# Head attention with q and k in two float32r parts: projection inside the attention loop, row maxima turned on TensorE

## The chip, the cores and the metric

The kernel runs as one program on one core of a Trainium2 chip. The metric is the time of the program on the device in microseconds (us). TensorE multiplies matrices into PSUM banks of 512 float32 columns, VectorE (DVE) and ScalarE (ACT) read PSUM, GpSimd (POOL) works on SBUF, and SyncE (SP) issues DMAs.

## The reference

Four blocks follow each other on `x` of shape (8, 1024, 128): a 16-head attention, a gated MLP, a causal attention and a soft mixture of experts, each with a residual sum and a layer norm. The change touches the first one alone:

```python
Q = split_heads(x @ q_w.T)          # 16 heads of 8, over 1024 positions, 8 batches
K = split_heads(x @ k_w.T)
V = split_heads(x @ v_w.T)
# over 16 blocks of 64 keys, with a running maximum m:
scores = jnp.einsum('bhqd,bhkd->bhqk', Q, K_blk) * SCALE
m_new = jnp.maximum(m, scores.max(axis=-1, keepdims=True))
corr = jnp.exp(m - m_new)
exp_scores = jnp.exp(scores - m_new)
l_new = chunk_sum * corr + chunk_sum
out_new = out * corr + jnp.einsum('bhqk,bhkd->bhqd', exp_scores, V_blk)
```

The denominator `l` depends on the maximum of all blocks but the last and on the maximum of all, so the kernel keeps both for each row.

## The kernel before

Two blocks of code matter here. `project_qkv` runs first, over all eight batches: TensorE projects x to q, k and v in float32, and ScalarE, VectorE and GpSimd split each q and k into three bfloat16 parts (`parts`). SyncE stores the parts to DRAM (`q_scr`, `k_scr`). From there `load_stacks` builds, for each group of four heads, stacks of 72 rows a head in which every part of q meets every part of k (`q_st`, `k_st`; with zero rows up to 96).

`head_attention` then runs over 64 units: 8 batches, 4 groups of four heads, 2 halves of 512 queries. Each engine has its own instruction stream, and the order of the work is the order in which it is written. For a unit, TensorE does in each of eight tiles of 128 keys:

- four `score_tile` matmuls (L508), one a head: keys by 512 queries into the next bank of a ring of three (`ring`). Three more rows of the stacks (96 to 98) add the negated row maximum, in three bfloat16 parts; ones stand against them in `k_st`.
- two `max_pair`s (L499), for the unit after the next: 128 queries by 1024 keys into `max_ps`, two matmuls; VectorE reduces them (`max_tile`, L412).
- `values` (L520): the four exponentials of the tile before times the values, into four 32-partition strips of `acc`.

ScalarE takes the exponential of each score (L479). The ring's order is a list, `TURNS`: scores, one turn "o" (the transposed output, L528) and one turn "n" (the transposed negated maxima, L533), padded to a multiple of three. `wait_bank` makes each turn wait until the turn three places earlier has been read. `values` of the tile before stands ahead of the score of head 3. The negated maxima go from GpSimd (`negate_max`) through TensorE (`turn_neg`), ScalarE (`copy_neg`), and two DMAs by way of DRAM (`load_bias`) into the q stack; a unit's first score waits for them.

## Time and profile before

| what | value |
|---|---|
| median of 3 runs | 2889.41 us (2887.18 to 2898.65) |
| span of the profiled execution | 2885.8 us |
| TensorE busy | 2658.6 us, 92% |
| VectorE busy | 1865.3 us, 65% |
| ScalarE busy | 1595.6 us, 55% |
| GpSimd busy | 340.3 us, 12% |

The span runs from the first to the last instruction of the one execution that was profiled; its own time is this span and what lies around it, and the fastest of the timed runs is 1.4 us above the span. Busy shares are averages over all four blocks and over stages with different limits. Matmuls are pipelined, so a high share of TensorE doesn't say that it is at its peak.

### The profile page before, as it was taken

Reading aid. Unit: us, or ns where it says so; the run is one execution under the profiler, and the core shown is the slowest. Engines: PE = TensorE matmul, PEld = TensorE weight load, DVE = VectorE, ACT = ScalarE, POOL = GpSimd, SP = SyncE. Lnnn points to the kernel's source line nnn. Section 1 sums busy time; section 2 is a strip of 40 time slices with the busy share of each in tenths; the row PEclk is TensorE's granted clock in tenths of the full one; section 3 lists DMA queues with packets and bytes.
Section 4 is the critical chain, followed back from the end, with each engine's and each line's share of the span. In section 5 each row is a group of like instructions: output and inputs, shape, how many; then the busy total and the mean of one; then the engine's idle time right before and its main releaser. Section 6 shows DMA issues by size and latency. Waiting matters only on the chain. (4 is left out here: it accounts for less than half of the span.)

```text
span 2885.8 us, 43003 instructions
## 1 busy us (share of the span) xinstructions
PE 2658.6 (92%) x13064; PEld 1137.8 (39%) x13064; DVE 1865.3 (65%) x3056; ACT 1595.6 (55%) x3035; POOL 340.3 (12%) x714
## 2 busy tenths in 40 slices
PE   6799999999999999999999979999999989885776
PEld 3123233232232332332332225455555547663665
DVE  4688888788787887887888812233222227776676
ACT  4277777677676776776777752323322224443443
POOL 3400000000000000000000000111001000003332
PEclk8699999999999999999999989999999989997998
DMA  7701011101001010111110000000000000000001
GB/s 237 230 18 42 18 35 26 33 21 42 19 18 42 19 42 19 35 26 31 23 42 19 2 15 8 8 7 7 4 7 4 0 0 1 0 1 1 15 15 29
DMA packets 61448, 83.82 MB, mean 29 GB/s; under 512 B 9680, under 2 KB 29008, under 8 KB 61264
## 3 DMA queue, kind: packets, MB, share of 16 engines
q1 hardware_dynamic: 54800, 73.62, 10.1%
q10 hardware_dynamic: 6464, 7.81, 0.8%
q8 instruction: 108, 1.77, 0.3%
q14 instruction: 76, 0.62, 0.1%
HBM read 55.45 MB, written 25.95 MB: 28 GB/s over the span
## 5 line engine op out<-in xcount | busy, mean ns | idle before, releaser
L412 DVE TENSOR_REDUCE blk_max<-max_ps 128x16 f32<-128x1024 f32 x1024 | 1205.1, 1218 | 269.7 <-PE max_ps L499 269.4
L479 ACT ACTIVATE prob<-bank 128x512 f32<-128x512 f32 x2048 | 1128.9, 596 | 436.8 <-PE bank L508 415.9
L508 PE MATMUL bank<-X,k_stack 99*128 99x512 bf16 x2048 | 720.1, 387 | 36.8 <-issue 27.1
L499 PE MATMUL max_ps<-k_stack,X 96*128 96x512 bf16 x2048 | 631.5, 390 | 15.7 <-PEq L80 11.1
L520 PE MATMUL bank<-prob,v_pad 128*32 128x512 f32 x4096 | 550.6, 610 | 0.7 <-ACT prob L479 0.7
L508 PEld LDWEIGHTS bank<-X,k_stack 99*128 99x128 bf16 x2048 | 167.5, 97 | 679.0 <-ACT prob L479 536.0
L499 PEld LDWEIGHTS max_ps<-k_stack,X 96*128 96x128 bf16 x2048 | 200.6, 99 | 242.2 <-DVE blk_max L412 31.6
L761 DVE SCALAR_TENSOR_TENSOR gated<-ring,w_s,silu 128x512 f32<-128x512 f32 x64 | 46.9, 749 | 342.7 <-ACT silu L824 256.8
L813 ACT ACTIVATE hid<-ring,w_g 128x512 f32<-128x512 f32 x128 | 88.0, 687 | 301.8 <-PE ring L890 301.7
L890 PE MATMUL ring<-gated,w_h 128*128 128x512 f32 x512 | 224.9, 592 | 0.0
L890 PE MATMUL ring<-hid,w_h 128*128 128x512 f32 x512 | 224.8, 592 | 0.0
L520 PEld LDWEIGHTS bank<-prob,v_pad 128*32 128x32 f32 x4096 | 80.8, 108 | 216.9 <-ACT prob L479 129.1
L890 PEld LDWEIGHTS ring<-hid,w_h 128*128 128x128 f32 x512 | 96.1, 190 | 115.3 <-issue 115.3
L890 PEld LDWEIGHTS ring<-gated,w_h 128*128 128x128 f32 x512 | 95.0, 190 | 108.1 <-issue 107.9
L874 PE MATMUL ring<-x1T,w_w 128*128 128x512 f32 x256 | 116.8, 600 | 0.7 <-ACT x1T L809 0.7
L353 POOL TENSOR_TENSOR v_pad<-v_in,zeros 128x256 f32<-128x256 f32 x32 | 23.1, 723 | 768.9 <-PE bank L520 580.6
L1024 ACT ACTIVATE pT<-turned 128x512 f32<-128x512 f32 (+2 forms) x96 | 43.6, 489 | 124.7 <-PE turned L1147 124.7
L1157 PE MATMUL outp<-xov,pT 128*128 128x128 f32 x576 | 77.9, 281 | 16.4 <-DVE pre_d L1069 9.0
L824 ACT ACTIVATE silu<-ring,w_s 128x512 f32<-128x512 f32 x64 | 42.4, 685 | 87.7 <-PE ring L874 86.5
L369 POOL TENSOR_TENSOR m_first<-first_max,zeros 128x16 f32 (+1 forms) x64 | 14.5, 226 | 641.9 <-DVE row_max L422 641.9
L1157 PEld LDWEIGHTS outp<-xov,pT 128*128 128x128 f32 x576 | 71.4, 193 | 31.2 <-issue 20.1
L427 DVE COPY oT<-bank 128x512 f32<-128x512 f32 x64 | 43.6, 681 | 49.0 <-PE bank L520 49.0
(186 smaller groups left out, 2316.8 us busy)
## 6 DMA issues: line engine op xcount, KB each, us to landing
X<-q_scr SPq DMA_DIRECT2D x96, 192.0 KB
k_stack<-k_scr SPq DMA_DIRECT2D x96, 192.0 KB
k_scr<-o_raw SPq DMA_DIRECT2D x40, 256.0 KB, 4.7
q_scr<-o_raw SPq DMA_DIRECT2D x24, 256.0 KB, 4.0
v_scr<-o_raw SPq DMA_DIRECT2D x8, 512.0 KB, 5.4
v_in<-v_scr SPq DMA_DIRECT2D x8, 512.0 KB, 7.5
x_in<-in_x SPq DMA_DIRECT2D x16, 256.0 KB, 2.8
out<-fin SPq DMA_DIRECT2D x8, 512.0 KB, 3.2
```

What stands on the lines that cost most here:

```text
L412: dve.tensor_reduce(blk_max[:, u % 2, s, :], max_ps[s % 2][:, :].rearrange("p (n k) -> p n k", k=KBLK), AX_X, ALU.max).then_inc(max_taken, 1)
L427: dve.tensor_copy(oT[:, :], acc[:, :]).then_inc(acc_copied, 1)
L479: act.activation(prob[:, t % 2, h, :], ring[bank_of(("s", t * G + h))][:, :], ACT.Exp, scale=SCALE0).then_inc(exp_done, 1)
L499: mm = pe.matmul(max_ps[s % 2][:, k * CH:(k + 1) * CH], q_st[g][0:AROWS, h, q0:q0 + P], k_st[g][0:AROWS, h, k * CH:(k + 1) * CH], start=Tr ...
L508: pe.matmul(ring[bank_of(turn)][:, :], k_st[g][0:BROWS, h, t * P:(t + 1) * P], q_st[g][0:BROWS, h, half * CH:(half + 1) * CH], start=True, ...
L520: mm = pe.matmul(acc[32 * h:32 * h + 32, :], v_pad[g % 2][:, t, h, :], prob[:, t % 2, h, :], start=(t == 0), stop=(t == NT - 1))
L761: dve.scalar_tensor_tensor(gated[:, m, :], ring[(2 * m + 1) % 4][:, :], scales["s2"][:, m:m + 1], silu[:, m % 2, :], ALU.mult, ALU.mult).t ...
L813: act.activation(dst[:, m, :], ring[n % 4][:, :], ACT.Gelu, scale=scale[:, m:m + 1]).then_inc(gelu_done, 1)
L874: pe.matmul(ring[(2 * m + o) % 4][:, :], w[:, m * P:(m + 1) * P], x1T[:, :], start=True, stop=True).then_inc(ab_done, 1)
L890: mm = pe.matmul(ring[n % 4][:, :], w[:, k, m * P:(m + 1) * P], src[:, k, :], start=(k == 0), stop=(k == MC - 1))
L1024: act.activation(pT[i % 2][:, p * QT:p * QT + n, :].rearrange("p a b -> p (a b)"), turned[k % 2][:, 0:n * P], ACT.Copy).then_inc(turn_copi ...
L1157: mm = pe.matmul(outp[:, 0:D], pT[i % 2][:, j, :], xov[par][:, j, :], start=(j == 0), stop=(j == i))
```

## The change

`project_qkv` is gone. `head_attention` projects the first batch at its start, and each further batch in six pieces (`project`, turns "p" of the ring) within units 1, 2 and 5 of the batch before; ScalarE copies a piece (`copy_piece`) and GpSimd splits q and k (`split_piece`; VectorE for the first batch). A part is now float32r instead of bfloat16, and two parts are kept instead of three, so that a head's products fill 32 rows: q high, q low, q high, q low against k high, k high, k low, k low. A stack holds four heads on 4 x 32 rows.

`score_tile` is two matmuls on the head's 32 rows: `minus` times the turned maxima, then k times q added to it. `max_pair` is two matmuls of two heads on neighbouring 32-row groups with 512 keys each. `split_max`, `turn_max` and `copy_max` bring the maxima to `maxT` in two parts with four transposes and one copy; `load_bias` with its DMAs is gone. The maxima run one and a half units ahead (`LEAD`) instead of two. The weights of the later blocks are loaded from SyncE's queue instead of ScalarE's.

```diff
--- before.py
+++ after.py
...
-BF16 = mybir.dt.bfloat16
+F32R = mybir.dt.float32r
...
-def project_qkv(nc, xT, wqT, wkT, wvT, q_scr, k_scr, v_scr, q_st, k_st, stack_loaded, parts, v_sb, qk_written, v_written):
...
+        TILES = G * QT
+        LEAD = TILES // 2
+        NBLK = 1 + NKB // 2
+        PIECES = 6
...
+        stage = [sb(f"stage_{n}", [P, 2, S], F32R) for n in "qk"]
+        q_st = [sb(f"q_stack{g}", [P, S], F32R) for g in range(NG)]
+        k_st = [sb(f"k_stack{g}", [P, S], F32R) for g in range(NG)]
...
+        max_parts = sb("max_parts", [P, QT, P])
+        maxT = [sb(f"maxT{i}", [P, CH], F32R) for i in range(2)]
+        minus = sb("minus", [P, P], F32R)
...
-        for t in range(NT):
-            TURNS += [("s", t * G + h) for h in range(G)]
-            TURNS += {2: [("o", 0)], 4: [("n", 0)], 5: [None], 7: [None]}.get(t, [])
+        for tile in range(NT):
+            TURNS += [("s", tile * G + h) for h in range(G)]
+            TURNS += {1: [("p", 0)], 2: [("o", 0)], 5: [("n", 0)], 6: [("p", 1)]}.get(tile, [])
+        def piece_of(u, i):
+            return {1: i, 2: 2 + i, 5: 4 + i}.get(u)
...
-            def load_bias(unit, u):
-
-                g, half = u % UNITS // 2, u % 2
-                sp.wait_ge(neg_copied, unit + 1)
-                sp.dma_start(nm_scr[half, :, :], negT[:, :]).then_inc(neg_written, 16)
-                sp.wait_ge(neg_written, unit * 16 + 16)
-                sp.dma_start(q_st[g][AROWS:BROWS, :, half * CH:(half + 1) * CH],
-                             nm_scr[half, :, :].rearrange("(i h q) p -> i h (q p)", i=NB, h=G)
-                             ).then_inc(bias_loaded, 16)
...
+            def load_x(n):
+                wait(sp, projected, n * PIECES)
+                sp.dma_start(xt[:, :], t["xT"][:, bass.ds(n * S, S)]).then_inc(x_loaded, 16)
+
+            def store_q(n):
+                sp.wait_ge(part_lo, n * 2 + 1)
+                sp.dma_start(q_scr[n].rearrange("p (r a) s -> p r (a s)", r=2),
+                             stage[0][:, :, :].bitcast(F32).rearrange("p a s -> p (a s)").unsqueeze(1).to_broadcast([P, 2, 2 * S])
+                             ).then_inc(q_stored, 16)
+
+            def store_k(n):
+                sp.wait_ge(part_lo, n * 2 + 2)
+                sp.dma_start(k_scr[n], stage[1][:, :, :].bitcast(F32)).then_inc(k_stored, 16)
+
+            def load_stacks(n, g):
+                rows = slice(g * G * HD, (g + 1) * G * HD)
+                sp.wait_ge(q_stored, n * 16 + 16)
+                sp.wait_ge(k_stored, n * 16 + 16)
+                sp.dma_start(q_st[g][:, :].bitcast(F32), q_scr[n, rows, :, :].rearrange("p j s -> (p j) s")
+                             ).then_inc(stack_loaded[g], 16)
+                sp.dma_start(k_st[g][:, :].bitcast(F32),
+                             k_scr[n, rows, :, :].rearrange("p a s -> (p a) s").unsqueeze(1).to_broadcast([2 * G * HD, 2, S])
...
+                    if u == 0 and not last:
+                        load_x(b + 1)
+                    if u == 2 and not last:
+                        store_q(b + 1)
+                    if u == 3 and not last:
+                        store_k(b + 1)
...
+            def split_piece(n, o):
+
+                pool.wait_ge(piece_copied, n * PIECES + (2 * o + 2))
+                wait(pool, (q_stored, k_stored)[o], n * 16)
+                pool.tensor_tensor(stage[o][:, 0, :], raw[:, o, :], zeros[:, 0, 0, 0:1].to_broadcast([P, S]),
+                                   ALU.add).then_inc(part_hi, 1)
+                pool.wait_ge(part_hi, n * 2 + (o + 1))
+                pool.tensor_tensor(stage[o][:, 1, :], raw[:, o, :], stage[o][:, 0, :].bitcast(F32),
+                                   ALU.subtract).then_inc(part_lo, 1)
...
+            def split_max(unit, tile0, u):
+
+                g = u % UNITS // 2
+                halves = max_parts[:, :, :].rearrange("p q (h c) -> p h q c", h=G)
+                flat = zeros[:, 0, :, 0:QT]
+                wait(pool, max_turned, unit)
+                pool.wait_ge(max_done, unit + 1)
+                pool.tensor_tensor(halves[:, :, :, 0].bitcast(F32R), row_max[:, u % 2, :, :], flat, ALU.add).then_inc(max_hi, 1)
+                pool.wait_ge(max_hi, unit + 1)
+                pool.tensor_tensor(halves[:, :, :, 1], row_max[:, u % 2, :, :], halves[:, :, :, 0], ALU.subtract).then_inc(max_split, 1)
+                pool.tensor_tensor(m_diff[:, bass.ds(tile0, QT), g * G:(g + 1) * G].rearrange("p q h -> p h q"),
+                                   first_max[:, u % 2, :, :], row_max[:, u % 2, :, :], ALU.subtract).then_inc(diff_kept, 1)
...
+                pair, q, half = s // (2 * QT), s // 2 % QT, s % 2
+                heads = slice(2 * pair, 2 * pair + 2)
+                dve.wait_ge(max_scored, unit * TILES + (s + 1))
+                if half == 0:
+                    dve.tensor_reduce(blk_max[:, u % 2, heads, q, 0], max_ps[half][:, :].rearrange("p (e k) -> p e k", e=2),
+                                      AX_X, ALU.max).then_inc(max_taken, 1)
+                else:
+                    dve.tensor_reduce(blk_max[:, u % 2, heads, q, 1:NBLK],
+                                      max_ps[half][:, :].rearrange("p (e n k) -> p e n k", e=2, k=KBLK),
+                                      AX_X, ALU.max).then_inc(max_taken, 1)
...
-            for u in range(2):
-                for s in range(G * QT):
-                    max_tile(u, u, s)
-                if u == 0:
-                    row_maxima(0, 0)
+            for s in range(TILES):
+                max_tile(0, 0, s)
+            row_maxima(0, 0)
+            for s in range(LEAD):
+                max_tile(1, 1, s)
+                    for i in range(TILES):
+                        ahead, s = 1 + (i + LEAD) // TILES, (i + LEAD) % TILES
+                        if not (last and u + ahead >= UNITS):
+                            max_tile(unit + ahead, u + ahead, s)
+                            if s == TILES - 1:
+                                row_maxima(unit + ahead, u + ahead)
...
+            def copy_piece(n, j, src):
+
+                act.wait_ge(projected, n * PIECES + (j + 1))
+                c = j % 2
+                if j < 4:
+                    wait(act, part_lo, n * 2 - 2 + j // 2 + 1)
+                    act.activation(raw[:, j // 2, c * CH:(c + 1) * CH], src, ACT.Copy).then_inc(piece_copied, 1)
+                else:
+                    wait(act, v_padded, n * NG)
+                    act.activation(v_in[:, c * QT:(c + 1) * QT, :].rearrange("p a b -> p (a b)"), src,
+                                   ACT.Copy).then_inc(piece_copied, 1)
...
-            def copy_neg(unit):
-
-                act.wait_ge(neg_turned, unit + 1)
-                wait(act, neg_written, unit * 16)
-                act.activation(negT[:, :], ring16[bank_of(("n", 0))][0:NB * G * QT, 0:P], ACT.Copy).then_inc(neg_copied, 1)
...
+            def copy_max(unit, u):
+
+                act.wait_ge(max_turned, unit + 1)
+                act.activation(maxT[u % 2][:, :], ring[bank_of(("n", 0))][:, :], ACT.Copy).then_inc(max_copied, 1)
...
+            def project(n, j, dst):
+
+                c = j % 2
+                if j == 0:
+                    pe.wait_ge(x_loaded, n * 16 + 16)
+                if j < 4:
+                    mm = pe.matmul(dst, w[j // 2][:, :], xt[:, c * CH:(c + 1) * CH], start=True, stop=True)
+                else:
+                    for i in range(QT):
+                        mm = pe.matmul(dst[:, i * D:(i + 1) * D], xt[:, (c * QT + i) * P:(c * QT + i + 1) * P], w[2][:, :],
+                                       start=True, stop=True)
+                mm.then_inc(projected, 1)
...
-                for k in range(2):
-                    mm = pe.matmul(max_ps[s % 2][:, k * CH:(k + 1) * CH], q_st[g][0:AROWS, h, q0:q0 + P],
-                                   k_st[g][0:AROWS, h, k * CH:(k + 1) * CH], start=True, stop=True)
+                for e in range(2):
+                    rows = slice((2 * pair + e) * 32, (2 * pair + e + 1) * 32)
+                    mm = pe.matmul(max_ps[half][:, e * CH:(e + 1) * CH], q_st[g][rows, q0:q0 + P],
+                                   k_st[g][rows, half * CH:(half + 1) * CH], start=True, stop=True)
...
-                pe.matmul(ring[bank_of(turn)][:, :], k_st[g][0:BROWS, h, t * P:(t + 1) * P],
-                          q_st[g][0:BROWS, h, half * CH:(half + 1) * CH], start=True, stop=True).then_inc(scored, 1)
+                rows = slice(h * 32, (h + 1) * 32)
+                wait_bank(turn, b, u, last)
+                dst = ring[bank_of(turn)][:, :]
+                pe.matmul(dst, minus[rows, :], maxT[part][rows, :], start=True, stop=False)
+                pe.matmul(dst, k_st[g][rows, tile * P:(tile + 1) * P], q_st[g][rows, part * CH:(part + 1) * CH],
+                          start=False, stop=True).then_inc(scored, 1)
...
-            def turn_neg(unit):
-                pe.wait_ge(neg_done, unit + 1)
-                pe.transpose(ring16[bank_of(("n", 0))][:, 0:P], neg_parts[:, :, :].rearrange("p i n -> p (i n)"),
-                             ident16[:, :]).then_inc(neg_turned, 1)
+            def turn_max(unit):
+                pe.wait_ge(max_split, unit + 1)
+                bank = ring[bank_of(("n", 0))]
+                for q in range(QT):
+                    mm = pe.transpose(bank[:, q * P:(q + 1) * P], max_parts[:, q, :], ident[:, :])
+                mm.then_inc(max_turned, 1)
...
+            pe.wait_ge(w_loaded, 3 * 16)
+            for j in range(4):
+                project(0, j, max_ps[j // 2][:, j % 2 * CH:(j % 2 + 1) * CH])
+            for j in range(4, PIECES):
+                project(0, j, ring[j % 2][:, :])
+            pe.wait_ge(piece_copied, PIECES)
+            for s in range(TILES):
+                max_pair(0, 0, 0, s)
+            for s in range(LEAD):
+                max_pair(0, 1, 1, s)
+            turn_max(0)
...
+                                i = 2 * tile + h
+                                ahead, s = 1 + (i + LEAD) // TILES, (i + LEAD) % TILES
+                                if not (last and u + ahead >= UNITS):
+                                    max_pair(b + (u + ahead) // UNITS, unit + ahead, u + ahead, s)
...
+                        if tile == 5 and not (last and u == UNITS - 1):
+                            wait_bank(("n", 0), b, u, last)
+                            turn_max(unit + 1)
+                        if tile in (1, 6) and piece_of(u, tile // 6) is not None and not last:
+                            wait_bank(("p", tile // 6), b, u, last)
+                            project(b + 1, piece_of(u, tile // 6), ring[bank_of(("p", tile // 6))][:, :])
...
```

Three places show what this makes of TensorE's order. The first is an ordinary tile in the first batch, from one `values` group (L520) to the next. Before: the score of head 3, then heads 0, 1 and 2 of the next tile with the two maximum pairs between them (`bank` is the ring, `bank3` is `acc`).

```order
L520 MATMUL bank3<-prob,v_pad0 32x512 x4
L508 MATMUL bank1<-X,k_stack0 128x512
L508 MATMUL bank2<-X,k_stack0 128x512
L499 MATMUL max_ps0<-k_stack1,X 128x512 x2
L508 MATMUL bank0<-X,k_stack0 128x512
L499 MATMUL max_ps1<-k_stack1,X 128x512 x2
L508 MATMUL bank1<-X,k_stack0 128x512
L520 MATMUL bank3<-prob,v_pad0 32x512 x4
```

Now, at a tile of the same kind (L403 is the product with the maxima, L404 k times q, L392 the maximum pair, L416 `values`):

```order
L416 MATMUL bank3<-prob,v_pad0 32x512 x4
L403 MATMUL bank0<-maxT0,minus 128x512
L404 MATMUL bank0<-q_stack0,k_stack0 128x512
L403 MATMUL bank1<-maxT0,minus 128x512
L404 MATMUL bank1<-q_stack0,k_stack0 128x512
L392 MATMUL max_ps0<-k_stack1,q_stack1 128x512 x2
L403 MATMUL bank2<-maxT0,minus 128x512
L404 MATMUL bank2<-q_stack0,k_stack0 128x512
L392 MATMUL max_ps1<-k_stack1,q_stack1 128x512 x2
L403 MATMUL bank0<-maxT0,minus 128x512
L404 MATMUL bank0<-q_stack0,k_stack0 128x512
L416 MATMUL bank3<-prob,v_pad0 32x512 x4
```

Each score has become two rows on one bank, so twelve matmuls of 512 columns stand between two `values` groups where eight stood. In both, the last score before `values` goes to the bank of the first score behind the `values` before.

The second place is the turn of the maxima. Before, one transpose (L533) stands between two scores:

```order
L520 MATMUL bank3<-prob,v_pad0 32x512 x4
L508 MATMUL bank2<-X,k_stack0 128x512
L533 MATMUL bank0<-ident16,neg_parts 128x128
L508 MATMUL bank1<-X,k_stack0 128x512
L499 MATMUL max_ps0<-k_stack1,X 128x512 x2
```

Now four float32 transposes (L431) stand there, a tile later:

```order
L416 MATMUL bank3<-prob,v_pad0 32x512 x4
L403 MATMUL bank1<-maxT0,minus 128x512
L404 MATMUL bank1<-q_stack0,k_stack0 128x512
L431 MATMUL bank2<-ident,max_parts 128x128 x4
L403 MATMUL bank0<-maxT0,minus 128x512
L404 MATMUL bank0<-q_stack0,k_stack0 128x512
L392 MATMUL max_ps0<-k_stack1,q_stack1 128x512 x2
L403 MATMUL bank1<-maxT0,minus 128x512
```

The turned maxima take a whole bank, and the next score on that bank waits for ScalarE's copy of it.

The third place is a projection piece (L375), which before stood in the block ahead of the attention, and now between the scores of two tiles:

```order
L416 MATMUL bank3<-prob,v_pad0 32x512 x4
L403 MATMUL bank1<-maxT1,minus 128x512
L404 MATMUL bank1<-q_stack0,k_stack0 128x512
L375 MATMUL bank2<-X,w_q 128x512
L403 MATMUL bank0<-maxT1,minus 128x512
L404 MATMUL bank0<-q_stack0,k_stack0 128x512
```

The piece takes a turn of the ring, so that the score two turns behind the next one waits for its copy.

## Rows read from the trace of the kernel before

**Rows 1.** The first line of the page.
```profile
span 2885.8 us, 43003 instructions
```

**Rows 2.** One line each, L479 and L412: durations in ns (min/median/max), first and last start.
```profile
L479 ACT ACTIVATE prob<-bank x2048: 581/597/616, 137.9 to 1695.7; 128x512 f32<-128x512 f32 x187
L412 DVE TENSOR_REDUCE blk_max<-max_ps x1024: 1209/1215/1226, 97.1 to 1654.6; 128x16 f32<-128x1024 f32 x171
```

**Rows 3.** Timeline of one round: start us, us, engine, line, operation.
```profile
1013.01 1.06 PE L520 MATMUL bank<-prob,v_pad 128*32 128x512 f32 x8
1014.01 0.60 PE L508 MATMUL bank<-X,k_stack 99*128 99x512 bf16 x2
1014.43 2.33 ACT L479 ACTIVATE prob<-bank 128x512 f32<-128x512 f32 x4 [0.72 <-PE bank L508]
1014.45 0.60 PE L499 MATMUL max_ps<-k_stack,X 96*128 96x512 bf16 x2
1015.08 0.10 PEld L508 LDWEIGHTS bank<-X,k_stack 99*128 99x128 bf16 x1 [0.53 <-ACT prob L479]
1015.09 0.39 PE L508 MATMUL bank<-X,k_stack 99*128 99x512 bf16 x1
1015.31 0.60 PE L499 MATMUL max_ps<-k_stack,X 96*128 96x512 bf16 x2
1015.75 0.38 PE L508 MATMUL bank<-X,k_stack 99*128 99x512 bf16 x1
1016.06 0.64 PE L520 MATMUL bank<-prob,v_pad 128*32 128x512 f32 x4
```

**Rows 4.** Timeline of the last unit, `values` alone.
```profile
1689.31 1.07 PE L520 MATMUL bank<-prob,v_pad 128*32 128x512 f32 x8
1691.92 1.06 PE L520 MATMUL bank<-prob,v_pad 128*32 128x512 f32 x8
1694.32 1.06 PE L520 MATMUL bank<-prob,v_pad 128*32 128x512 f32 x8
```

**Rows 5.** Timeline of VectorE: the accumulator's copy, once a unit, at the end.
```profile
1611.30 0.68 DVE L427 COPY oT<-bank 128x512 f32<-128x512 f32 x1
1635.07 0.68 DVE L427 COPY oT<-bank 128x512 f32<-128x512 f32 x1
1657.98 0.69 DVE L427 COPY oT<-bank 128x512 f32<-128x512 f32 x1 [1.32 <-PE bank L520]
1678.02 0.69 DVE L427 COPY oT<-bank 128x512 f32<-128x512 f32 x1 [19.35 <-PE bank L520]
1697.53 0.69 DVE L427 COPY oT<-bank 128x512 f32<-128x512 f32 x1 [18.81 <-PE bank L520]
```

**Rows 6.** Timeline of the projection's first microseconds.
```profile
6.72 2.04 PE L213 MATMUL proj_q<-xt,w_q 128*128 128x512 f32 x2 [6.72 <-DMA xt<-in_xT]
10.86 0.69 DVE L162 TENSOR_TENSOR rest<-proj_q,o_raw 128x512 f32<-128x512 f32 x1
```

**Rows 7.** Windows: stretch, busy us by engine, granted clock, DMA share, GB/s.
```profile
97.00:137.30 40.30, 31.72 (x65) 4.37 (x63) 36.96 (x33) 0.27 (x1) 18.23 (x19) 0.50 0.84 240
```

**Rows 8.** Timeline of the MLP: fp32 matmuls of 512 columns and their weight loads.
```profile
1739.35 0.19 PEld L890 LDWEIGHTS ring<-hid,w_h 128*128 128x128 f32 x1 [0.24 <-issue]
1739.77 2.74 PE L890 MATMUL ring<-hid,w_h 128*128 128x512 f32 x6
1739.78 0.19 PEld L890 LDWEIGHTS ring<-hid,w_h 128*128 128x128 f32 x1 [0.24 <-issue]
```

**Rows 9.** Timeline of a steady unit: transposes and the maxima's copy.
```profile
1005.07 0.60 PE L528 MATMUL bank<-ident,oT 128*128 128x128 f32 x4
1005.51 0.38 PE L508 MATMUL bank<-X,k_stack 99*128 99x512 bf16 x1
1011.88 0.26 ACT L465 ACTIVATE negT<-bank 48x128 bf16<-48x128 bf16 x1
```

**Rows 10.** Timeline of TensorE at the start of a batch.
```profile
524.98 0.60 PE L508 MATMUL bank<-X,k_stack 99*128 99x512 bf16 x1 [6.15 <-issue]
```

More of the change, by code:

```diff
@@ L28 @@
 NKB = S // KBLK
[L29 to L32 removed]
+QT = CH // P
 UNITS = 2 * NG
@@ L283, in head_attention @@
[L283 to L288 removed]
+        x_loaded, w_loaded = sem("x_loaded"), sem("w_loaded")
+        projected, piece_copied = sem("projected"), sem("piece_copied")
@@ L322, in batch @@
+            for tile, src in zip(w, (t["wqT"], t["wkT"], t["wvT"])):
+                sp.dma_start(tile[:, :], src).then_inc(w_loaded, 16)
+            load_x(0)
+            store_q(0)
+            store_k(0)
+            load_stacks(0, 0)
+            load_stacks(0, 1)
+            for dst, src, done in loads:
+                sp.dma_start(dst, src).then_inc(done, 16)
             def batch(b, first, last):
@@ L513, in values @@
+            def values(b, unit, u, tile):
                 g = u % UNITS // 2
-                if t == 0:
+                if tile == 0:
                     wait(pe, acc_copied, unit)
@@ L544, in batch @@
                     unit = b * UNITS + u
-                    ahead = not (last and u >= UNITS - 2)
-                    for t in range(NT):
-                        if t == 0:
-                            pe.wait_ge(bias_loaded, unit * 16 + 16)
+                    pe.wait_ge(max_copied, unit + 1)
+                    for tile in range(NT):
                         for h in range(G):
                             if h == G - 1:
-                                if t > 0:
-                                    values(b, unit, u, t - 1)
+                                if tile > 0:
+                                    values(b, unit, u, tile - 1)
```

437 lines of the change are left out of this document (115 added, 322 removed).

## The prediction

> **What bounds the kernel now.** I read the page first: the profiled execution spans 2885.8 us [rows 1], and the three runs have a median of 2889.41, so I add 3.6 us to a sum on the span. The exponentials' line then gives the stages: scores and exponentials run from 137.9 to 1695.7 us, the maxima start at 97.1 [rows 2], and what stands before that is the projection with its stores. The change touches these two stages only; the 1190 us behind them stay.
>
> In the long stage I read one stretch between two `values` groups, which I call a round; a unit has eight. In [rows 3] a round is the `values` group at 1013.01 (32-column matmuls), the first score 1.00 us later, two maximum pairs and the scores between them, the last score at 1015.75 and the next `values` 0.31 later. Matmuls of 512 bf16 columns follow each other every 0.22 us. Back to back a round needs 1.00 + 7 x 0.22 + 0.31 = 2.85.
>
> But TensorE isn't the whole story. [Rows 3] also show a chain: score for head 3 at 1014.01; its exponential 0.42 later, at 1014.43; 0.66 after that (1015.09) the score that waits for its bank. The ring has three banks, so a score waits for the exponential three turns back, and each round one score waits for the exponential of head 3 issued just behind `values`: head 2's in four rounds of a unit, head 1's in the other four (this follows from `TURNS`). If it is head 2's, the chain is 1.00 + 0.42 + 0.66 + 0.31 = 2.39; if head 1's, one score more, 2.61. The last units, which have no maximum pairs, show just that: `values` at 1689.31, 1691.92 and 1694.32, so 2.61 and 2.40 [rows 4]. With pairs, head 2's rounds are streaming-bound (2.85) and head 1's are chain plus one score and one pair, 2.39 + 3 x 0.22 = 3.05, as the round in [rows 3]. Four of each make 23.6; the trace has 23.77 between the copies of two steady units (1611.30, 1635.07) [rows 5]. So chain and stream are near each other, and cutting the stream alone buys little. VectorE's 16 reductions of 1.22 a unit [rows 2] are 19.5, below both.
>
> **The change part by part.**
>
> *Front.* Projecting all batches goes; one batch is projected, split and stored, and the maxima lead by 24 tiles instead of 32. First projection matmul at 6.7 now [rows 6]; I take 8, for the load is twice as large. Two q pieces are four instructions of about 1 us each at the start (2.04 for two), then a copy; split: two VectorE passes over 1024 columns, 0.69 per 512 [rows 6], so 2.8: q ready at 15.6, k at 19.7. Stores of 2 MB and 1 MB at the 240 GB/s of the stretch before the first score [rows 7] take 12.5, with an allowance of 2 us to land: 30. Stacks of group 0, 1 MB, 4.2 + 2: 36.4. Turning the maxima comes after the 24th pair, which needs 22 reductions and the row maxima: 22 x 1.2, an allowance of 1.2 for the row maxima and their splits, 1.2 for turn and copy: 28.8, so the first score about 66 instead of 137.3 (0.6 before the first exponential). **-71 us**; with stores at half or twice that rate 80 and 58, so -57 to -79.
>
> *Matmul cost.* A float32r matmul stands nowhere in the trace. In the order of instructions it is one instruction of 512 columns. Below: the bf16 matmul's 0.22. Above: one fp32 instruction, whose weight loads follow each other every 0.43 [rows 8]. I take 0.22: fp32 needs two instructions for its parts (0.86 altogether, four times bf16), float32r one with one part.
>
> *Overlap.* A score is now two matmuls on the same 32 rows (the maxima's, then k times q), a pair two matmuls on neighbouring 32 rows; twelve matmuls a round instead of eight. Whether matmuls on different 32-row groups run side by side isn't shown. On the column side it is: eight `values` instructions of 512 columns over four 32-column groups take 1.00 us to the next matmul [rows 3], where eight fp32 instructions one after another would take 3.4 [rows 8]. So between full overlap and none I take full, as nearest.
>
> *Round with overlap.* In-order starts, same rows one after another: head 3's two at 1.00 and 1.22; head 0's at 1.22 and 1.44; then pairs and head 1 fit before head 2 is due. But the chain grows by two matmuls: head 3's score is only done by its second matmul, and the waiting score's second matmul stands ahead of the next `values`. Head 2's rounds: 2.39 + 2 x 0.22 = **2.83**. Head 1's rounds: its first matmul at 1.00 + 0.22 + 0.42 + 0.66 = 2.30, second 2.52, the pair beside it, head 2's at 2.74 (rows still held by the pair, or start order) and 2.96, `values` at **3.27**. By the new `TURNS` head 1 waits in the rounds behind tiles 1, 2, 5 and 6. Four of each: 24.40.
>
> *Turns.* Four transposes are spaced 0.11 [rows 9]; around them I charge the change between 32-row and full matmuls like that around `values` (0.31 - 0.22 = 0.09 in, 1.00 - 0.86 = 0.14 out). The turned output then delays head 0's matmul to 2.12, nearly hidden under the 2.30: +0.04. The turned maxima (tile 5, where pair and heads 0 and 1 share rows, so they queue): 2.12, 2.34, 2.56, 2.78, 3.00, 3.21, 3.43, then 0.31: 3.74, **+0.47**; ScalarE's longer copy (0.60 by the exponential's 512 columns, for 0.26 [rows 9]) ends at 2.78 and stays hidden. Unit: 24.91, +1.14. Over 62 units +71. The last unit and a half have no pairs and are chain alone (head 1's rounds 3.05): about 24.3 and 23.5 against 20.04 and 19.51 [rows 5], +8.
>
> *Projection pieces.* 42 of them, each 0.86 on TensorE, waited for by head 2's turn through the piece's copy: behind tile 1 the round comes to 3.79 (+0.52), behind tile 6 4.17 (+0.90). 21 x 1.42 = **+30**.
>
> *Costing nothing:* q's and k's splits move to GpSimd's queue ahead of `split_max`, which comes due two rounds later at the earliest. SP now waits in `store_q` and `store_k`, and the stack loads queue behind, but those are needed two units on; the weights' loads move from ScalarE's queue to SP's, behind the first stacks, and are needed at the stage's end. The bias's two DMAs vanish, but no steady unit waited for them. The stall at a batch's start (6.15, for nothing the profile shows [rows 10]) I keep. Reductions keep their size, and 23.77 - 19.5 - 0.68 for the accumulator's copy [rows 5] leaves VectorE over 3 us a unit for the row maxima; were that cover gone, each of its late microseconds would be one a unit, 64 in all.
>
> Sum: 2885.8 - 71 + 71 + 8 + 30 = 2924; with 3.6, **2927 us**, +1.3%.
>
> **Weighed against the Trainium skill.** On overlap, the Trainium skill (TensorE: Matmul & The Clock Gate, Part 3) states that matmuls on distinct 32-row groups run at once and gives 3.07 times for four; no row here shows it. By it twelve matmuls would take some four slots (an estimate), and the chain would still decide, so the sum is the same; it lowers only the chance of no overlap. The same part says that a weight load overlaps matmuls in flight only where the row group differs. The rows here disagree for full matmuls: loads of 0.19 run while the matmul before streams [rows 8].
>
> **Rivals.**
> - *No overlap of row groups* (or float32r at 0.43). Twelve starts: 1.00 + 11 x 0.22 + 0.31 = 3.73 a round; each turn 0.44 of transposes and each piece 0.86, both with 0.23 for the change of shape, about +0.69 and +1.10. Unit 31.2: 62 x 7.45 + 12 + 46 = +520, 2885.8 + 449 + 3.6 = 3338. For it: 32-row overlap isn't shown; against it: the column groups'. 0.17.
> - *Second matmul's weights aren't hidden.* Both matmuls of a score sit on the same rows; if the second's load (0.19, [rows 8]) waits for the first, the chain grows by 2 x 0.19 a round: 512 x 0.38 = +195, 3122; with half of it 3025. Against it stands the load row above. The sentence of the Trainium skill (TensorE: Matmul & The Clock Gate, Part 3) on row groups would have it so. 0.13.
> - *Faster: a cheap change of shape.* If leaving and entering 32-row matmuls costs nothing, `values` to score is 0.86 rather than 1.00 and score to `values` 0.22 rather than 0.31: 0.23 x 512 = -118, 2809; half of it 2868. It decides from 0.07 a round (38 us: no change); 0.10 brings 0.5% below. For it: fewer rows to pass; against it: the columns that cause both gaps stay. 0.18.
> - *The forecast*, 2927, own range 2880 to 2980 (front -57 to -79, shape changes 0.05 a round either way): 0.52.
>
> **How the numbers follow.** A measurement of this kernel can tell about 0.5% from no change. Faster by that means below 2875: the cheap change of shape, and a little of the forecast's low end, 0.22. Within it (2875 to 2904): the forecast's lower part, 0.15. Slower: the rest, 0.63. The range leaves out no overlap (0.17) and the last few hundredths of the fast end: 2815 to 3130.
>
> **What would show it.** Right: first exponential near 66 us; steady units near 24.9 between the copies of the accumulator; the score's first matmul waiting for the exponential, ScalarE still idle some 0.7 us a round for TensorE; TensorE's busy share lower than now. Wrong: score starts 0.22 apart throughout with no two in flight (no overlap); the two matmuls of a score 0.4 apart (weights, or the rate); `values` to score well under 1.00 (change of shape); a unit start waiting for stacks or for the turned maxima, or a round waiting for VectorE, which I hold to be free.

## The result and the profile after

The change made the kernel slower: 3002.70 and 3019.92 us against a median of 2888.3, a ratio of 1.0429 (95% interval 1.0381 to 1.0478). Two further executions took 4296.46 and 6168.27 us, at mean granted clocks of 0.574 and 1.0; no trace of them was kept, and they are left out of the ratio. I had forecast 2927 and a range to 3130: the sign held, the size was a third of what came.

The page of the changed kernel, its span, its busy times and the granted clock in 40 slices; then two lines of the views by source line (durations in ns, first and last start):

```profile
span 3000.9 us, 46128 instructions
PE 2749.5 (92%) x15304; PEld 1360.1 (45%) x15304; DVE 1828.3 (61%) x3018; ACT 1582.9 (53%) x3003; POOL 299.4 (10%) x449
PEclk6899999999997999997999998999999998997998
...
L331 ACT ACTIVATE prob<-bank x2048: 591/597/620, 59.8 to 1816.3; 128x512 f32<-128x512 f32 x187
L261 DVE COPY oT<-bank x64: 679/681/692, 101.5 to 1818.0; 128x512 f32<-128x512 f32 x64
```

The exponentials start at 59.8 instead of 137.9 [rows 2], which gives 78; the last one starts at 1816.3 instead of 1695.7. So the stage between takes 1756.5 us instead of 1557.8, 199 more, and what stands behind it 1184.6 instead of 1190.1. TensorE's busy share is the same 92%, and ScalarE still waits for it.

The timeline of one plain round, from one `values` to the next (start us, us, engine, line, operation):

```profile
1005.37 1.06 PE L416 MATMUL bank<-prob,v_pad 128*32 128x512 f32 x8
1006.37 0.51 PE L403 MATMUL bank<-maxT,minus 32*128 32x512 f32 x2
1006.38 0.49 PE L392 MATMUL max_ps<-k_stack,q_stack 32*128 32x512 f32 x1
1006.38 0.50 PE L403 MATMUL bank<-maxT,minus 32*128 32x512 f32 x1
1006.70 0.40 PE L404 MATMUL bank<-q_stack,k_stack 32*128 32x512 f32 x2
1007.12 1.57 ACT L331 ACTIVATE prob<-bank 128x512 f32<-128x512 f32 x3 [0.99 <-PE bank L404]
1007.77 0.18 PEld L403 LDWEIGHTS bank<-maxT,minus 32*128 32x128 f32 x1 [0.66 <-ACT prob L331]
1007.77 0.49 PE L403 MATMUL bank<-maxT,minus 32*128 32x512 f32 x1 [0.23 <-ACT prob L331]
1007.88 0.18 PEld L404 LDWEIGHTS bank<-q_stack,k_stack 32*128 32x128 f32 x1
1008.11 0.39 PE L404 MATMUL bank<-q_stack,k_stack 32*128 32x512 f32 x1
1008.43 0.64 PE L416 MATMUL bank<-prob,v_pad 128*32 128x512 f32 x4
```

Two things are to be seen. Matmuls of different 32-row groups do start together: several stand at 1006.37 and 1006.38, where before they followed each other 0.22 apart [rows 3]. And the chain is the one the forecast named, but longer: `values` to head 3's first matmul 1.00, to its second 0.33, exponential 0.42 later, 0.65 to the score that waits, 0.34 to its second matmul, 0.32 to the next `values`: 3.06, where I had 2.83. The last unit, which has no maximum pairs, shows the same 3.07, so it is the chain and not the queue of matmuls:

```profile
1805.29 1.07 PE L416 MATMUL bank<-prob,v_pad 128*32 128x512 f32 x8
1808.36 1.07 PE L416 MATMUL bank<-prob,v_pad 128*32 128x512 f32 x8
```

The accumulator's copy, once a unit: around a unit without pieces in the loop, then around one in the last batch.

```profile
1060.20 0.68 DVE L261 COPY oT<-bank 128x512 f32<-128x512 f32 x1
1086.24 0.68 DVE L261 COPY oT<-bank 128x512 f32<-128x512 f32 x1
...
1638.83 0.68 DVE L261 COPY oT<-bank 128x512 f32<-128x512 f32 x1
1664.72 0.68 DVE L261 COPY oT<-bank 128x512 f32<-128x512 f32 x1
```

That is 26.04 and 25.89 instead of 23.77 [rows 5]; units with two pieces take 27.6.

One thing I had not looked for: at the loop's edge at 933 us TensorE's granted clock falls to its lower level (1.2 GHz of 2.4), and stays there for some 38 us. It does so once more at the edge at 1380, for 44 us. At the loop's five edges TensorE stands still for 3.10, 3.06, 2.24, 1.64 and 2.03 us; behind the two longest the clock was at its lower level for under 4 us, so the length of the gap alone doesn't decide it. The windows (stretch and its length; busy us and instructions of TensorE, its weight loads, VectorE, ScalarE and GpSimd; granted clock, DMA share, GB/s):

```profile
920.00:932.00 12.00, 11.44 (x80) 5.07 (x81) 9.46 (x11) 8.30 (x16) 0.64 (x3) 1.00 0.00 1
932.00:944.00 12.00, 9.76 (x48) 3.73 (x40) 6.54 (x6) 5.11 (x10) 0.73 (x1) 0.63 0.02 4
944.00:956.00 12.00, 11.74 (x48) 4.51 (x44) 4.81 (x4) 4.66 (x9) 0.00 (x0) 0.50 0.01 1
956.00:968.00 12.00, 12.00 (x50) 4.96 (x46) 5.19 (x6) 4.94 (x9) 0.64 (x3) 0.50 0.00 0
968.00:980.00 12.00, 11.22 (x70) 4.69 (x68) 8.07 (x8) 6.95 (x14) 0.00 (x0) 0.81 0.01 1
```

### The profile page after: what moved, and what is told of

It is laid out like the page before. It is cut to its first block and busy times, and to the rows that moved or that the text cites. A ratio compares the mean times of both kernels' runs of the same rounds, so it can differ in the third digit from the quotient of the medians.

```text
span 3000.9 us, 46128 instructions
## 1 busy us (share of the span) xinstructions
PE 2749.5 (92%) x15304; PEld 1360.1 (45%) x15304; DVE 1828.3 (61%) x3018; ACT 1582.9 (53%) x3003; POOL 299.4 (10%) x449
## 5 line engine op out<-in xcount | busy, mean ns | idle before, releaser
L331 ACT ACTIVATE prob<-bank 128x512 f32<-128x512 f32 x2048 | 1086.6, 600 | 564.8 <-PE bank L404 558.3
L242 DVE TENSOR_REDUCE blk_max<-max_ps 128x2 f32<-128x1024 f32 x512 | 627.6, 1226 | 467.0 <-PE max_ps L392 456.8
L403 PE MATMUL bank<-maxT,minus 32*128 32x512 f32 x2048 | 689.3, 494 | 79.8 <-ACT prob L331 62.2
L392 PE MATMUL max_ps<-k_stack,q_stack 32*128 32x512 f32 x2048 | 638.9, 468 | 26.1 <-DMA k_stack<-k_scr 13.7
L245 DVE TENSOR_REDUCE blk_max<-max_ps 128x16 f32<-128x1024 f32 x512 | 623.0, 1217 | 8.7 <-PE max_ps L392 7.4
L403 PEld LDWEIGHTS bank<-maxT,minus 32*128 32x128 f32 x2048 | 286.1, 187 | 713.0 <-ACT prob L331 623.8
L404 PE MATMUL bank<-q_stack,k_stack 32*128 32x512 f32 x2048 | 567.8, 400 | 0.0
L416 PE MATMUL bank<-prob,v_pad 128*32 128x512 f32 x4096 | 566.5, 626 | 0.7 <-ACT prob L331 0.7
L392 PEld LDWEIGHTS max_ps<-k_stack,q_stack 32*128 32x128 f32 x2048 | 283.7, 191 | 111.1 <-DVE blk_max L245 66.9
L404 PEld LDWEIGHTS bank<-q_stack,k_stack 32*128 32x128 f32 x2048 | 299.8, 191 | 3.1
L416 PEld LDWEIGHTS bank<-prob,v_pad 128*32 128x32 f32 x4096 | 81.6, 109 | 193.7 <-ACT prob L331 131.6
```

Of the source, the lines that this page charges most:

```text
L242: dve.tensor_reduce(blk_max[:, u % 2, heads, q, 0], max_ps[half][:, :].rearrange("p (e k) -> p e k", e=2), AX_X, ALU.max).then_inc(max_tak ...
L245: dve.tensor_reduce(blk_max[:, u % 2, heads, q, 1:NBLK], max_ps[half][:, :].rearrange("p (e n k) -> p e n k", e=2, k=KBLK), AX_X, ALU.max) ...
L331: act.activation(prob[:, tile % 2, h, :], ring[bank_of(("s", tile * G + h))][:, :], ACT.Exp, scale=SCALE0).then_inc(exp_done, 1)
L392: mm = pe.matmul(max_ps[half][:, e * CH:(e + 1) * CH], q_st[g][rows, q0:q0 + P], k_st[g][rows, half * CH:(half + 1) * CH], start=True, sto ...
L403: pe.matmul(dst, minus[rows, :], maxT[part][rows, :], start=True, stop=False)
L404: pe.matmul(dst, k_st[g][rows, tile * P:(tile + 1) * P], q_st[g][rows, part * CH:(part + 1) * CH], start=False, stop=True).then_inc(scored, 1)
```

## The experiments

My theory (A below) was that the chain decides and that each score's second matmul costs what stands between the two, 0.33 to 0.34. The rivals were that a part of it is the longer load of four-byte weights (B), that weights on the same rows aren't hidden, and that the clock is to blame.

**One matmul a score.**

```diff
-                pe.matmul(dst, minus[rows, :], maxT[part][rows, :], start=True, stop=False)
-                pe.matmul(dst, k_st[g]..., q_st[g]..., start=False, stop=True)
+                pe.matmul(dst, k_st[g]..., q_st[g]..., start=True, stop=True)
```

> The matmul that subtracts the maxima is left out, so a score is one float32r matmul and the exponentials are those of unsubtracted scores. Theory A (the chain of head 3's exponential holds two extra matmuls, each of which costs the 0.33 to 0.34 us that stand between the two of a score): a plain round of 3.06 falls by 0.67 to 2.39, and a unit without pieces from 26.0 to 21 or a little more, where VectorE's 19.5 of reductions and 0.7 of copy begin to show; span 2690 to 2730. Theory B (0.11 of each 0.34 is the longer load of four-byte weights that stands before any float32r matmul that waited, 0.22 is the second matmul): a round falls by 0.45 to 2.61, a unit to 22.4, span about 2770. Rival (rounds are set by how many matmuls TensorE starts, wherever they stand): four starts of 0.22 fewer a round would be 2.2, with VectorE then the bound at 20.5 a unit.

Measured: span 3006.6, no gain, but for a reason none of the three foresaw. First a round at full clock, then the accumulator's copies at half clock (a unit with pieces) and at full:

```profile
1608.38 1.07 PE L415 MATMUL bank<-prob,v_pad 128*32 128x512 f32 x8
1609.38 0.49 PE L403 MATMUL bank<-q_stack,k_stack 32*128 32x512 f32 x2
1609.90 1.57 ACT L331 ACTIVATE prob<-bank 128x512 f32<-128x512 f32 x3 [0.57 <-PE bank L403]
1610.56 0.50 PE L403 MATMUL bank<-q_stack,k_stack 32*128 32x512 f32 x1 [0.22 <-ACT prob L331]
1610.98 0.64 PE L415 MATMUL bank<-prob,v_pad 128*32 128x512 f32 x4
...
894.39 0.69 DVE L261 COPY oT<-bank 128x512 f32<-128x512 f32 x1 [0.59 <-PE bank L415]
933.40 0.69 DVE L261 COPY oT<-bank 128x512 f32<-128x512 f32 x1 [0.59 <-PE bank L415]
...
1657.28 0.68 DVE L261 COPY oT<-bank 128x512 f32<-128x512 f32 x1
1679.64 0.68 DVE L261 COPY oT<-bank 128x512 f32<-128x512 f32 x1
```

At full clock the round is 2.60 and the unit 22.36: theory B (2.61 and 22.4), and faster than before. One bf16 score in the kernel before took 0.42 to its exponential and 0.31 to `values` [rows 3]; one float32r score takes 0.52 and 0.42. So 0.10 to 0.11 a score is the load of four-byte weights that stands open behind a wait, and the second matmul costs 0.23. The rate of the matmul isn't it: a float32r matmul whose load ran ahead takes 0.39 in the changed kernel (1008.11), one behind a wait 0.49 (1007.77), while bf16 takes 0.38 to 0.39 either way [rows 3]. But the mean granted clock was 0.852 for 0.952, and in the stretches at 0.50 a unit takes 35.7, or 39.01 with pieces.

**All heads on the same 32 rows.** Every `rows` became `slice(0, 32)`, in scores and pairs; the four heads of a group all compute head 0.

> All heads and all maximum pairs read rows 0 to 31 of the stacks, so the four heads of a group all compute head 0; the number of matmuls, copies and exponentials is the same. Theory (matmuls on different groups of 32 rows run side by side, and that hides five or six of the twelve of a round): now they queue at 0.22 to 0.34 each, a round is 3.7 to 5.0, a unit 30 to 40, span 3250 to 3900. Rival (no real overlap; the starts that are 0.01 us apart are only records): rounds stay at 3.06 and the span near 3000. It also shows the spacing of many float32r matmuls on the same rows in a queue: 0.22 if only the first load of a chain is exposed, 0.34 if every load is.

Measured: span 5217.8, and the whole stage at a clock of 0.50. A round from `values` to `values` with two matmuls of its queue on the same rows, and the window:

```profile
1498.01 1.94 PE L416 MATMUL bank<-prob,v_pad 128*32 128x512 f32 x8
...
1500.89 0.62 PE L403 MATMUL bank<-maxT,minus 32*128 32x512 f32 x1
1501.32 0.62 PE L404 MATMUL bank<-q_stack,k_stack 32*128 32x512 f32 x1
...
1505.29 1.94 PE L416 MATMUL bank<-prob,v_pad 128*32 128x512 f32 x8
...
100.00:3000.00 2900.00, 2900.00 (x7915) 1542.64 (x7914) 959.88 (x878) 946.24 (x1609) 97.55 (x185) 0.50 0.05 17
```

The changed kernel's own stretch at half clock:

```profile
937.89 1.94 PE L416 MATMUL bank<-prob,v_pad 128*32 128x512 f32 x8
942.81 1.94 PE L416 MATMUL bank<-prob,v_pad 128*32 128x512 f32 x8
```

The overlap is real: without it a round is 7.28 at this clock, against 4.92 with it. And matmuls that queue on the same rows start 0.43 apart at half clock, and 0.23 at full (503.12 to 503.35 in the kernel below whose scores are issued three times): their loads are hidden, so the second rival falls. The Trainium skill (TensorE: Matmul & The Clock Gate, Part 3) states that a load overlaps running matmuls only on different row groups; these rows disagree with it.

**The first matmul of head 3 ahead of `values`.**

```diff
...
+                if h < G - 1:
+                    minus_max(b, u, tile, h, last)
...
+                                minus_max(b, u, tile, h, last)
                                 if tile > 0:
                                     values(b, unit, u, tile - 1)
```

> Only the first matmul of head 3's score (minus by the turned maxima) moves ahead of the values group; the same matmuls, the same result. Chain theory: after values head 3's score needs one matmul instead of two, 1.00 instead of 1.33 to the matmul that ends it; but the early one waits for its bank, for head 0's exponential of the same tile, about 0.5 after head 3's, so values comes some 0.17 later: round 2.90, unit 24.7, span about 2920. If that bank is free earlier than I think, up to 2.73 a round and 2830. Rival (the number of matmuls and of changes of shape decides, not their place on the chain): a change of shape or of rows more stands ahead of values and nothing is gained: 3000 or a little more.

Measured: 3048 to 3133 in four runs, at full clock a unit of 26.3 and a plain round of 3.09:

```profile
693.72 1.07 PE L423 MATMUL bank<-prob,v_pad 128*32 128x512 f32 x8
694.72 0.50 PE L411 MATMUL bank<-q_stack,k_stack 32*128 32x512 f32 x1
...
695.90 0.50 PE L401 MATMUL bank<-maxT,minus 32*128 32x512 f32 x1
696.24 0.38 PE L411 MATMUL bank<-q_stack,k_stack 32*128 32x512 f32 x1
696.39 0.50 PE L401 MATMUL bank<-maxT,minus 32*128 32x512 f32 x1
696.81 0.64 PE L423 MATMUL bank<-prob,v_pad 128*32 128x512 f32 x4
```

A miss for my number. The early matmul starts 0.49 behind head 2's first one, for it waits for head 0's exponential; but `values` then comes 0.25 later and not 0.17, and head 3's remaining matmul, now first behind `values`, shows its own load. What it saves is 0.23, so nothing is gained; longer stretches at half clock make the rest.

**No pieces in the loop.** `piece_of` returns `None`, and all batches attend over the first batch's q, k and v; the splits and stores of the further batches go too.

> The loop's projection pieces with their copies, splits and stores are left out, so all batches attend over the first batch's q, k and v. Pieces theory: 21 units of 27.6 become 26.0, and nothing else changes: span some 35 us shorter, 2966, if the granted clock stays as it was. Clock theory: the pieces are the only full matmuls of 512 columns in the loop; without them the stretches at half clock behind a batch's start (37 and 44 us in the changed kernel's profile, each worth 13 to 16 us) grow, as they did to 215 us in the kernel with one matmul a score, and the span is 3000 or more with a lower clock.

Measured: span 2991.6. Every steady unit is 26.0, so the pieces cost 21 x 1.65 = 35. Only 9 us of it show in the span: the stretches at half clock grew, as the clock theory said (units of 42.55, 38.94 and 42.55 behind two batch starts), and the mean granted clock fell to 0.940, though the span stayed under its 3000.

**Folding the maxima into the score.** Every fourth of a head's 32 rows held q low times k low. It now holds minus one in k and zero in q, and VectorE adds q to the turned maxima.

```diff
+                dve.tensor_tensor(maxT[part][:, :], ring[bank_of(("n", 0))][:, :],
+                                  q_st[g][:, part * CH:(part + 1) * CH].bitcast(F32), ALU.add).then_inc(max_copied, 1)
...
-                pe.matmul(dst, minus[rows, :], maxT[part][rows, :], start=True, stop=False)
-                pe.matmul(dst, k_st[g]..., q_st[g]..., start=False, stop=True)
+                pe.matmul(dst, k_st[g]..., maxT[part][rows, :], start=True, stop=True)
```

> The lo x lo row of each dimension (one row in four of a head's 32) carries the maxima instead: minus one in k's stack, zero in q's, and VectorE adds q's rows to the turned maxima, so a score is one float32r matmul with the maxima subtracted in it. Chain theory: as for the kernel without that matmul, rounds of 2.39 to 2.61, but VectorE now has 19.5 of reductions, 0.7 for the accumulator, 0.7 for the new sum and about 0.5 of row maxima, 21.4 a unit, and is the bound or next to it: unit 21.5 to 23, front some 4 us longer for k's second stored megabyte, span 2690 to 2790, faster than both kernels. Rival (the matmuls' number doesn't matter, float32r's waits do): unit near 26, span near 3000.

Measured: 3025 to 3284 in six runs, at mean clocks of 0.85 to 0.75. Units are 22.45 at full clock, as expected, and 35.65 at half.

**A filler of 128 rows**, one or two a round in the folded kernel, one in the changed kernel.

```diff
+                if s % 2 in FILL:
+                    pe.matmul(max_ps[half][:, CH:2 * CH], q_st[g][:, q0:q0 + P], k_st[g][:, half * CH:(half + 1) * CH],
+                              start=True, stop=True)
```

> The folded kernel with one matmul more a round: a float32r matmul of all 128 rows and 512 columns into the bank that the first maximum pair of the tile then overwrites, its result used by nobody. At full clock the folded kernel's units took 22.45 us, at half clock 35.7, and it was at half for most of the stage. Clock theory (the granted clock falls where TensorE's work is sparse 32-row matmuls and stays where it has full ones): the clock stays at full for more of the stage, units 22.5 to 23.5, span 2750 to 2850. Rival (the clock falls at the idle gap of the loop's edges and comes back by chance, whatever runs between): stretches at half clock as before, span above 3000. Rival two (the filler delays the chain by its 0.34 in every round): full clock but 25 a unit, 2900.

> As the one before, with the filler ahead of both maximum pairs of a tile, two a round. Clock theory: full clock throughout; TensorE then has 1.00 for values, eight 32-row matmuls and two full ones, so rounds are 2.7 to 3.0 and units 23 to 24.5: 2790 to 2890, above the one-filler kernel if that one already holds the clock, and below it if it does not.

> The changed kernel itself with one filler a round ahead of the tile's first maximum pair. Clock theory: the two stretches at half clock inside the loop (29 us lost) go, and the filler hides in the 0.4 to 0.7 that TensorE waits each round for the exponential: about 2970, and every timed run alike. If the filler delays head 2's score by 0.2 to 0.3 in each round, 0.25 x 512 = 128 us more: 3100.

Measured: 3525 to 4011, 3659 to 4218, and 4594 to 4598 (1.592 times the kernel before, 1.5896 to 1.5944). All three worse, and the last one at a clock of 0.50 for the whole stage though TensorE was busy throughout. The filler's neighbours in the folded kernel, at full clock, and the window of the changed kernel with it:

```profile
2016.63 0.50 PE L413 MATMUL bank<-maxT,k_stack 32*128 32x512 f32 x2
2017.06 0.50 PE L398 MATMUL max_ps<-k_stack,q_stack 128*128 128x512 f32 x1
2017.49 0.50 PE L402 MATMUL max_ps<-k_stack,q_stack 32*128 32x512 f32 x2
```

```profile
100.00:3000.00 2900.00, 2898.88 (x9831) 1143.05 (x9829) 1120.35 (x1044) 1067.05 (x1908) 114.52 (x220) 0.50 0.06 19
```

A full matmul between 32-row ones starts 0.43 from its neighbour on either side, where 32-row matmuls on the same rows follow each other in 0.22 to 0.23. Why the clock stayed at the lower level with it I could not settle.

**Batches written out** instead of the loop over batches 1 to 6, in the changed kernel, in the folded one (there also one fp32 matmul behind each of the front's maximum pairs) and in the kernel before.

```diff
-            with eng.Fori(1, B - 1) as b:
+            for b in range(1, B - 1):
```

> The changed kernel with the attention's batches written out instead of a loop over batches 1 to 6; the same instructions otherwise. Loop-edge theory (the 2.2 us gap at the loop's edge is what lets TensorE's clock fall in this kernel, whose 32-row matmuls then leave it at half for 37 and 44 us): no gap, no fall behind the start, units of 25.9 and 27.6 throughout, span about 60 less, 2940, and the timed runs alike. Rival (the clock falls by itself in this work): stretches at half clock in places that are no batch's start, span near 3000 or above. The chain theory wants the 3.06 of a plain round unchanged either way: still slower than the kernel before.

> The folded kernel (one float32r matmul a score) with the batches written out, and with one full fp32 matmul behind each maximum pair of the front, into the accumulator's bank that is not yet used, so that TensorE starts its first unit at full clock. Loop-edge theory: full clock nearly throughout, units 22.45 and 24.2, 64 x 22.45 + 21 x 1.75 + 63 of front + 1185 behind: 2720 to 2760, faster than both kernels. Rival (32-row work alone lets the clock fall): stretches of 35.7 a unit again, 3000 or more.

> The kernel before with its attention's batches written out in the same way. The five loop edges cost it 43 us in its profile; without them 2845 if straight code has no such gaps, 2889 if the gaps are of the program's length and not of the loop. Its clock was back at full within 7 to 10 us of each edge, so I expect no more gain than these gaps.

Measured: the changed kernel 2953 to 2959 in three runs and 2999 in a fourth, at a mean clock of 0.921; ratio 1.0238 (1.0208 to 1.0269). The profiled one is at full clock from 115 to 1770 us, units 25.90. The kernel before 2831 to 2838, ratio 0.9826 (0.9803 to 0.9849). Its span is 57 us shorter (2829.0), but its edges cost 44 of them, as I had read from its profile: its exponentials run from 133.6 to 1647.1, 1513.5 instead of 1557.8. The rest stands ahead of the stage (4) and behind it (8), where the edit changes no instruction. The folded kernel 2776 to 3127, median 2858: without edges its clock still falls inside a batch (here the second, in its fourth unit). Windows of the changed kernel first, then of the folded one just before and behind such a fall:

```profile
115.00:1770.00 1655.00, 1586.64 (x10613) 675.67 (x10612) 1217.76 (x1160) 1138.82 (x2164) 121.97 (x244) 1.00 0.10 35
```

```profile
347.00:403.00 56.00, 53.12 (x331) 19.30 (x328) 47.68 (x48) 42.89 (x82) 10.53 (x11) 1.00 0.19 68
405.00:830.00 425.00, 421.35 (x1620) 148.46 (x1620) 239.36 (x232) 204.60 (x390) 20.66 (x46) 0.50 0.09 32
```

The Trainium skill (Runtime: NRT & Kernel Launch, Instruction fetch mechanics) says that a taken branch breaks the fetch of instructions ahead. The trace agrees: TensorE stands still for 2.24 us at the edge at 933, for nothing the profile shows, and the written-out code has no such gap at any start of a batch.

**More 32-row matmuls off the chain.** The folded, written-out kernel, with head 0's score (and head 1's, where head 2 waits) issued two or three times.

```diff
+                again = AGAIN if h == 0 or (h == 1 and not waits_head1) else 0
+                for i in range(1 + again):
+                    mm = pe.matmul(dst, k_st[g]..., maxT[part][rows, :], start=True, stop=True)
```

> The folded, written-out kernel, in which the scores of head 0 (and of head 1 in the rounds whose chain ends with head 2) are issued twice into the same bank, on the same 32 rows, so without a change of shape: the work per round rises from eight 32-row matmuls to nine or ten, off the chain. Sparse-work theory (at twelve 32-row matmuls a round the clock stayed at full for 1655 us once the loop's edges were gone; at eight it falls by itself inside a batch): fewer stretches at half clock, span 2740 to 2800 in every timed run, units 22.5 to 23. Rival (what lets the clock fall is the idle time in which the chain waits, and the second matmuls only fill time that was not the idle one): stretches as before, 2776 to 3127 as the kernel without them. Cost theory: each second matmul delays the chain by up to 0.23: units 24 and over, no gain.

> The same with these scores issued three times: ten to twelve 32-row matmuls a round, as many as the changed kernel has, without its second matmul on the chain. Sparse-work theory: full clock from the first units to the last, units 22.5 to 23.5, span 2740 to 2800 in every timed run. Rival: the clock falls as often as in the kernel without them.

Measured: twice, 2757 to 2791 in six runs, ratio 0.9616 (0.9579 to 0.9654); three times, 2789 to 2797 in five, ratio 0.9691 (0.9678 to 0.9705). Window and a unit of the first:

```profile
115.00:1580.00 1465.00, 1415.81 (x9385) 578.58 (x9377) 1244.79 (x1230) 1105.80 (x2109) 121.65 (x246) 1.00 0.12 44
...
458.63 0.68 DVE L267 COPY oT<-bank 128x512 f32<-128x512 f32 x1
481.29 0.68 DVE L267 COPY oT<-bank 128x512 f32<-128x512 f32 x1
```

Work that nobody needs makes the kernel steadier: full clock over the profiled stage, 22.66 a unit, and no run above 2797, where five of the seven without it took 2832 to 3127. The fastest runs lie close (2776 without it, 2757 with it). So what runs between matters, not the edge alone: with eight 32-row matmuls a round the folded kernel's clock fell inside batches, with some of them issued again it stood at 1.00 through the stage. Whether the number of matmuls does it or the waiting time that they fill is not separated. The version with scores issued twice beats both kernels, and the kernel before written out too.

## Why the prediction came out as it did

Right: the front (-78 for -71, as the first stacks landed by 29.6 and not 36.4), the overlap of row groups, the chain as the bound, no gain from the shorter stream, the pieces (+35 for +30), the last units (+10 for +8). One of the signs I had named failed: TensorE's busy share stayed at 92%. The rival of a cheap change of shape is out: `values` to score is still 1.00 and score to `values` 0.32.

The step that failed is **the round with overlap**, head 2's 2.83: its base of 2.39 was taken from bf16 rows, and a float32r score that has waited first loads four-byte weights, 0.10 to 0.11 more, twice a round. The base is 2.60, as the kernel with one matmul a score showed, and with two second matmuls of 0.23 it is 3.06. The 0.22 for a second matmul was right, though the order of instructions, from which I took it, can't show it: a projection piece in float32 is one row there too, and the trace has two instructions for each. For float32r it has one (2048 for L403).

Head 1's rounds came near by two errors that cancel. Its first matmul starts 2.41 behind `values` for my 2.30 (928.51 to 930.92), again for the load; the next `values` follows 0.89 later for my 0.97, as heads 1 and 2 run side by side. In the last batch these rounds are 3.30 and 3.37, and 3.65 with the turned maxima, for my 3.27, 3.31 and 3.74. So a unit is 25.89 and not 24.91, 0.94 of that 0.98 from head 2's four rounds: 62 x 2.12 = 131 instead of 71, 60 of the 76 us that were missing. I had weighed only whether the second load is hidden, and it is; that the first one grows with the data type I did not cost, though loads of both kinds stood in [rows 3] and [rows 8]. My rival with half of the second load came to 3025, near the measured time, by luck: with one matmul a score the 0.10 is still there, and each matmul that went took only 0.23 with it.

Smaller terms were put at nothing. Of the stage's 199 us, 131 + 10 + 35 are told above. Of the other 23, the first unit has 12: TensorE's clock is at 0.50 from 60 to 90 us, and from its first exponential to its copy of the accumulator the unit takes 41.7 us for 27.6 before, 2 of which are counted already. Units inside the loop are 0.15 longer than those outside it, 7 in all. The stalls at a batch's start, which I kept as they were, came out nearly even: each is shorter than before, but two starts at half clock (38.99 and 42.00 for units of 26.0) bring them to 46 us above plain units, for 43. Written out, the changed kernel at full clock is still 127 us longer than the kernel before written out (2956.0 against 2829.0), so the clock isn't the cause of the sign.

Open: why two executions took 4296 and 6168 us. The kernel with a filler, at half clock throughout, took 4594, which makes a long stretch at half clock likely for the first, but no trace shows it. The second had a mean clock of 1.0, so the clock doesn't explain it. What lets the clock fall, at an edge or inside a batch, stays open too.

## What to carry to other kernels

Where a chain of waits bounds a kernel, cost every instruction behind a wait with its own weight load and data type; the load that hides in a queue stands open there. Cutting TensorE's work is not free of its clock: read the granted clock stage by stage, after an edit as before it, and at a loop's edge. An experiment that removes work and gains nothing may have lost to the clock; compare stretches at the same clock before judging the mechanism.

## What the hardware showed that I had not expected

The granted clock stood at 0.50 for 2900 us in which TensorE was busy for all of them (heads on the same rows; 2898.88 with the filler), and at 1.00 for 1655 us in which it was busy for 1586.64. In a queue on the same rows, float32r matmuls of 512 columns start 0.22 to 0.23 apart on 32 rows, like bf16, but a load of 128 columns takes 0.18 instead of 0.10. The Trainium skill (TensorE: Matmul & The Clock Gate, Part 2) gives a load by its columns alone, which holds for bf16 (an estimate of 0.107 from its formula) and not for four-byte weights.
